# GpSimd's first and last transfers in a one-core graph layer: a drain ahead of the first gather, the first gather on an index column of its own, the last scatters in another order with one wait

## The chip, the cores and the metric

One core of a Trainium2 chip runs the whole layer. The metric is the device time of one execution in microseconds (us), as the median of several executions. One execution was also profiled; its rows are what is read below. Engines are named as the profile names them: PE is TensorE, DVE is VectorE, ACT is ScalarE, POOL is GpSimd, SP is SyncE. A "q" behind a name (POOLq) is the engine's sequencer, which reads the program, waits on semaphores and hands instructions to its engine.

## The reference, cut to what matters

x has 100,000 nodes of 128 features, and there are 25,000 edges (src, dst, 64 attributes each), sorted by dst.

```python
h = jnp.maximum(_layernorm(x, axis=-1), 0.0)
row, col = src, dst
m_in = jnp.concatenate([h[row], edge_attr_64], axis=1)
messages = jax.nn.relu(m_in @ msg_w1 + msg_b1) @ msg_w2 + msg_b2
aggregated = jax.ops.segment_sum(messages, col, num_segments=100000)
u_in = jnp.concatenate([h, aggregated], axis=1)
return x + jax.nn.relu(u_in @ upd_w1 + upd_b1) @ upd_w2 + upd_b2
```

Every node gets a dense update of its own row. A node with incoming edges gets another value, since its aggregate is not zero, and the kernel computes those rows apart.

## The kernel before, in words

The work goes in 49 groups (G = 49, LAST = 48). Group g has 2048 nodes (16 tiles of 128 rows, in xin) and 512 edges (4 chunks of 128, C = 4). Nodes are loaded in order by SP, normalised, put through the update on PE and stored to out by SP (line 362; the last group in four quarters, line 372). Edges lag one group behind: the source rows (xs) and target rows (xd) of an edge group are gathered from x by POOL with indirect DMAs of 128 rows each, four for xs and four for xd. PE and DVE form the messages, a masked running sum along the sorted edges makes the segment sums (line 888), and line 920 adds the update onto xd; it then signals v_oute. POOL scatters the four chunks of xd onto rows of out with four more indirect DMAs (`scatter`, lines 508 to 511). A scatter has to come after the dense store of the same rows.

POOL's program, the one that the change touches, runs in this order (lines 396 to 559):

- Memsets and an affine_select that make the identity matrix for PE (lines 396 to 405).
- `first_gather` (lines 407 to 416): sixteen gathers for edge groups 0 and 1. Their row numbers are in first_idx, which is made on the chip: SP loads the first 1024 of src and of dst as 16 rows of 128 (line 280), DVE casts them, PE transposes them (line 935), DVE casts them back (line 734) and signals s_first.
- A look at a flag (lines 418 to 420), with a branch around a slow path for unsorted edges that is not taken here.
- Gathers for groups 2 and 3 and then the loop over g (lines 518 to 537). Turn g gathers group g + 4 and scatters group g - 1, so a full turn has twelve indirect DMAs. At g = LAST - 1 a `pool.drain()` stands behind the scatter of group 46 (line 537). The turn g = LAST then scatters group 47.
- Line 539 waits until the scatters of every group up to 47 have landed, over the eight semaphores s_scat. A branch on `late` follows (line 541), which is not taken here. Then come the waits for the last v_oute and the last store, and the four scatters of group 48 (line 558), which use out_idx, and a wait for their landing (line 559).

```python
            for k in range(RE):
                pool.wait_ge(s_scat[k], 16 * C * (LAST // RE))
            with pool.If(late != 0):
                ...
            pool.wait_ge(v_oute, G)
            pool.wait_ge(s_store[LAST % R], 16 * (LAST // R + Q))
            scatter(LAST, out_idx)
            pool.wait_ge(s_scat[LAST % RE], 16 * C * (LAST // RE + 1))
```

ACT's program begins with a wait for s_zero (a memset of POOL, line 399), and then issues its loads of weights (lines 589 to 595).

The order on every engine is written out by hand, with semaphores between the engines.

Of the kernel before, what the change touches and what calls it, by code (L numbers as in the profile page):

```python
# [6 lines left out]
def bass_preln_gnn(  # L7
# [32 lines left out]
    i32 = mybir.dt.int32  # L40
# [6 lines left out]
    P = 128  # L47
    T = 16
    GN = P * T
    C = 4  # L50
# [3 lines left out]
    LAST = G - 1  # L54
# [4 lines left out]
    RE, EDGE_AHEAD = 8, 4  # L59
# [22 lines left out]
    with ctx:  # L82
        def sb(name, shape, dt=f32):
            return ctx.enter_context(nc.sbuf_tensor(name, shape, dt))
# [4 lines left out]
        def sem(name):  # L89
            return ctx.enter_context(nc.semaphore(name))  # L90
# [34 lines left out]
        xs = [sb(f"xs{s}", [P, C, D]) for s in range(RE)]  # L125
# [34 lines left out]
        in_idx, out_idx = sb("in_idx", [P, G, 2, C], i32), sb("out_idx", [P, G, C], i32)  # L160
        starts = sb("starts", [P, G, C])
        first_idx = sb("first_idx", [P, 2, AHEAD, C], i32)
        row_idx = sb("row_idx", [P, G, C], i32)
        o_idx = sb("o_idx", [P, C], i32)
        rank_col, src_col, dst_col = (o_idx[0:G, n:n + 1] for n in range(3))
# [17 lines left out]
        s_scat = [sem(f"s_scat{s}") for s in range(RE)]  # L183
# [20 lines left out]
        v_init = sem("v_init")  # L204
        s_raw, s_rawf, s_first_ps, s_first = sem("s_raw"), sem("s_rawf"), sem("s_first_ps"), sem("s_first")
        s_again, s_gathered, s_zero = sem("s_again"), sem("s_gathered"), sem("s_zero")
        s_wv, s_xs0 = sem("s_wv"), sem("s_xs0")
        s_ends, s_ends_ps, s_starts = sem("s_ends"), sem("s_ends_ps"), sem("s_starts")
        s_firsts, s_firsts_ps = sem("s_firsts"), sem("s_firsts_ps")
# [39 lines left out]
        def col(v):  # L249
            return v.rearrange("(n a) -> n a", a=1)  # L250
# [140 lines left out]
        def _(pool):  # L391
            def carry_wait(n=0):

                pool.tensor_tensor(out=pad[:, n:n + 1], in0=ident[0:1, 0:1], in1=ident[0:1, 0:1], op=ALU.add)
# [9 lines left out]
                               base=0, pattern=[[-1, P]], channel_multiplier=1).then_inc(s_ident, 1)  # L404
            pool.wait_ge(s_ident, 3)

            def first_gather(n, t, g, landed_sem):
                for c in range(C):
                    pool.indirect_dma_start(t[:, c, :], None, x,
                                            bass.IndirectOffsetOnAxis(first_idx[:, n, g, c:c + 1], 0)).then_inc(landed_sem, 16)  # L410

            pool.wait_ge(s_first, 1)
            first_gather(0, xs[0], 0, s_xs0)
            first_gather(1, xd[0], 0, s_src[0])
            first_gather(0, xs[1], 1, s_src[1])
            first_gather(1, xd[1], 1, s_src[1])

            pool.wait_ge(s_flag, 1)
            unsorted = pool.value_load(flags[0:1, 0:1])
            with pool.If(unsorted != 0):  # L420
# [15 lines left out]
                for b in range(SB):  # L436
# [5 lines left out]
                    with pool.Fori(0, GE) as c:  # L442
                        n = c * STEPS + 1
# [61 lines left out]
                    pool.indirect_dma_start(t[:, c, :], None, x,  # L505
                                            bass.IndirectOffsetOnAxis(in_idx[:, g, n, c:c + 1], 0)).then_inc(s_src[g % RE], 16)

            def scatter(g, table):
                for c in range(C):
                    pool.indirect_dma_start(out, bass.IndirectOffsetOnAxis(table[:, g, c:c + 1], 0), xd[g % RE][:, c, :], None,  # L510
                                            bounds_check=NODES - 1, oob_is_err=False).then_inc(s_scat[g % RE], 16)

# [5 lines left out]
            for g in range(G):  # L518
                n, old = g + EDGE_AHEAD, g + EDGE_AHEAD - RE
                if n < G:  # L520
                    if old >= 0:
                        pool.wait_ge(s_ye, 2 * old + 1)
                    gather(0, xs[n % RE], n)
                    if old >= 0:
                        pool.wait_ge(s_scat[n % RE], 16 * C * (old // RE + 1))
                        pool.wait_ge(s_keep[n % RE], 16 * (old // RE + 1))
                    gather(1, xd[n % RE], n)
                if g == 1:
                    pool.wait_ge(s_idx, 2)
                    pool.wait_ge(s_late_flag, 1)  # L530
                    late = pool.value_load(flags[0:1, 1:2])
                if g > 0:
                    pool.wait_ge(v_oute, g)
                    pool.wait_ge(s_store[(g - 1) % R], 16 * ((g - 1) // R + 1))
                    scatter(g - 1, row_idx)
                if g == LAST - 1:
                    pool.drain()
            for k in range(RE):
                pool.wait_ge(s_scat[k], 16 * C * (LAST // RE))

            with pool.If(late != 0):
                pool.wait_ge(s_store[LAST % R], 16 * (LAST // R + Q))
                for k in range(RE):
                    pool.wait_ge(s_keep[k], 16 * (LAST // RE))
                with pool.Fori(0, LAST) as g:
                    pool.tensor_copy(o_idx[:, :], out_idx[:, g, :]).then_inc(s_oi, 1)
                    pool.dma_start(xd[1][:, :, :], erow_dram[bass.ds(g * GE, GE), :].rearrange("(p c) d -> p c d", c=C)).then_inc(s_back, 16)
                    pool.wait_ge(s_back, 16 * (g + 1))
                    pool.wait_ge(s_oi, g + 1)
                    carry_wait()  # L550
                    for c in range(C):
                        pool.indirect_dma_start(out, bass.IndirectOffsetOnAxis(o_idx[:, c:c + 1], 0), xd[1][:, c, :], None,
                                                bounds_check=NODES - 1, oob_is_err=False).then_inc(s_late, 16)
                    pool.wait_ge(s_late, 16 * C * (g + 1))
                    carry_wait(1)
            pool.wait_ge(v_oute, G)
            pool.wait_ge(s_store[LAST % R], 16 * (LAST // R + Q))
            scatter(LAST, out_idx)
            pool.wait_ge(s_scat[LAST % RE], 16 * C * (LAST // RE + 1))


        @block.scalar
        def _(act):
# [15 lines left out]
            def norm_edges(e, js):  # L579

                s, n = e % 2, (e + 1) % 2
                for j in js:
# [3 lines left out]
                    if k == C - 1:  # L586
                        last.then_inc(s_ye, 1)

            act.wait_ge(s_zero, 1)
            for t, v in ((W2[:, :], msg_w2), (U1b[:, :], upd_w1[D:2 * D, :]), (b2[:, 0:1], col(msg_b2)), (b2[:, 32:33], col(msg_b2)),  # L590
                         (b2[:, 64:65], col(msg_b2))):
# [527 lines left out]
```

## Time and profile before

| what | value |
|---|---|
| time, median of 3 executions | 771.35 us (771.07 to 771.47) |
| the profiled execution's own time | 771.18 us |
| its span, first to last instruction | 769.3 us |
| PE busy | 739.5 us (96%) |
| DVE busy | 701.3 us (91%) |
| ACT busy | 694.9 us (90%) |
| POOL busy | 573.1 us (74%), 599 instructions |
| mean granted clock of TensorE | 0.991 |

The span is 1.88 us shorter than that execution's time; what lies around it is not in the trace. POOL's busy time counts an indirect DMA from its start until its descriptors are made, not until its data has landed. The idle time between two such instructions is not in it.

### The profile page before, as it was taken

How to read it: one execution, taken by the hardware profiler on the slowest of the kernel's cores; microseconds unless marked ns; L12 is line 12 of the kernel's file. 1: busy time of each engine (PE TensorE's matmuls, PEld its weight loads, DVE VectorE, ACT ScalarE, POOL GpSimd, SP SyncE). 2: the span in 40 equal slices, each digit the busy share in tenths (PEclk: the TensorE clock that was granted, in tenths of full speed). 3: DMA queues.
4: the chain of work that ended last, by engine and by line, in shares of the span. 5: the costliest groups of instructions: out<-in, count | busy, mean ns of one | idle time of the engine just before them, and what ended most of it. 6: DMA issues, size and time to landing. Idle time of an engine off the chain costs nothing.

```text
span 769.3 us, 15297 instructions
## 1 busy us (share of the span) xinstructions
PE 739.5 (96%) x4242; PEld 539.9 (70%) x4242; DVE 701.3 (91%) x2575; ACT 694.9 (90%) x1541; POOL 573.1 (74%) x599
## 2 busy tenths in 40 slices
PE   3999999999999999999999999999999999999992
PEld 2667777776777777777777677777767776777771
DVE  6899999999999999999999999999999999999961
ACT  4999999999999999999999999999999999999990
POOL 6777777777777777777777777777777777777754
PEclk9999999999999999999999999999999999999996
DMA  6776676576667657666766775767676677666440
GB/s 193 236 244 190 226 237 207 197 243 233 196 239 239 216 206 241 237 196 244 245 208 215 239 236 194 251 193 253 215 241 237 195 253 239 208 224 221 145 174 29
DMA packets 75263, 166.02 MB, mean 216 GB/s; under 512 B 39404, under 2 KB 46852, under 8 KB 62764
## 3 DMA queue, kind: packets, MB, share of 16 engines
q1 hardware_dynamic: 54924, 128.53, 48.1%
q0 software_dynamic: 18816, 36.12, 16.0%
q10 hardware_dynamic: 1440, 0.40, 0.4%
q8 instruction: 35, 0.57, 0.3%
q14 instruction: 48, 0.39, 0.2%
HBM read 90.59 MB, written 76.86 MB: 218 GB/s over the span
## 4 chain that ended last, share of the span: by engine, by line
PE 91%; issue 3%; DVE 2%; POOL 1%; DMA 1%; ACT 1%; POOLq 0%; SPq 0%; DVEq 0%; ACTq 0%
PE bP L963 22%; PE bO L973 22%; PE bT L954 17%; PE bE L973 5%; PE bP L1062 5%; PE bP L1065 5%; PE bM L1028 5%; PE bM L1026 5%; POOL out_dram L510 1%; PE bM L954 1%; PE bM L1024 1%; PE bE L967 1%; DMA xin<-in_x_dram 1%; DVE y L810 1%; DVE xin L856 0%
## 5 line engine op out<-in xcount | busy, mean ns | idle before, releaser
L510 POOL DMA_INDIRECT out_dram<-xd,row_idx x192 | 192.0, 1000 | 67.9 <-issue 67.3
L973 PEld LDWEIGHTS bO<-U,uT 128*128 128x128 f32 x1568 | 198.3, 192 | 47.2 <-issue 46.9
L505 POOL DMA_INDIRECT xs<-in_x_dram,in_idx x188 | 181.9, 967 | 57.3 <-issue 56.7
L505 POOL DMA_INDIRECT xd<-in_x_dram,in_idx x188 | 178.3, 948 | 57.3 <-issue 57.3
L973 PE MATMUL bO<-U,uT 128*128 128x128 f32 x1568 | 207.0, 275 | 0.0
L963 PE MATMUL bP<-hT,U1a 128*128 128x512 f32 x392 | 205.2, 605 | 0.0
L856 DVE TENSOR_TENSOR xin<-bO,xin 128x512 f32<-128x512 f32 x196 | 133.7, 682 | 30.4 <-PE bO L973 30.0
L742 DVE BATCH_NORM_STATS2 st<-xin 128x6 f32<-128x128 f32 x784 | 155.7, 273 | 2.2 <-DMA xin<-in_x_dram 2.2
L570 ACT ACTIVATE y<-xin,shift,rstd 128x128 f32<-128x128 f32 x348 | 149.7, 494 | 0.8 <-DVE y L810 0.8
L654 ACT ACTIVATE uT<-bP,c 128x512 f32<-128x512 f32 x196 | 133.6, 682 | 13.0 <-PE bP L963 13.0
L810 DVE TENSOR_SCALAR y<-xin,mean,rstd 128x128 f32<-128x128 f32 x436 | 127.5, 363 | 5.5 <-DVE rstd L791 0.5
L954 PE MATMUL bT<-ident,y 128*128 128x128 f32 x784 | 121.9, 279 | 4.9 <-DVE y L810 3.7
L565 ACT ACTIVATE hT<-bT 128x512 f32<-128x512 f32 x196 | 115.4, 589 | 6.2 <-PE bT L954 0.6
L954 PEld LDWEIGHTS bT<-ident,y 128*128 128x128 f32 x784 | 90.0, 142 | 42.8 <-ACT y L570 35.8
L584 ACT ACTIVATE ys<-xs,shift,rstd 128x128 f32<-128x128 f32 x196 | 80.8, 483 | 16.6 <-DVE shift L801 16.6
L584 ACT ACTIVATE yd<-xd,shift,rstd 128x128 f32<-128x128 f32 x196 | 85.5, 490 | 0.0
L963 PEld LDWEIGHTS bP<-hT,U1a 128*128 128x128 f32 x392 | 63.2, 191 | 27.6 <-issue 23.0
L807 DVE COPY bO<-c 128x512 f32<-128x512 f32 x98 | 67.6, 690 | 1.7
L888 DVE TENSOR_TENSOR_SCAN run<-mask,run,bM 128x512 f32<-128x512 bf16 x49 | 62.7, 1280 | 4.3 <-PE bM L1093 4.2
L659 ACT ACTIVATE bO<-c 128x512 f32<-128x512 f32 x96 | 58.1, 605 | 0.0
L973 PEld LDWEIGHTS bE<-U,ueT 128*128 128x128 f32 x392 | 51.4, 192 | 4.4 <-ACT ueT L721 2.6
L973 PE MATMUL bE<-U,ueT 128*128 128x128 f32 x392 | 51.9, 276 | 1.9 <-ACT ueT L721 1.9
(117 smaller groups left out, 900.2 us busy)
## 6 DMA issues: line engine op xcount, KB each, us to landing
xin<-in_x_dram SPq DMA_DIRECT2D x49, 1024.0 KB
out_dram<-xin SPq DMA_DIRECT2D x48, 1024.0 KB, 4.2
erow_dram<-xd SPq DMA_DIRECT2D x48, 256.0 KB, 4.5
ea<-in_edge_attr_dram SPq DMA_DIRECT2D x49, 128.0 KB
mask<-mask_dram SPq DMA_DIRECT2D x49, 128.0 KB, 3.3
out_dram<-xd,row_idx POOLq DMA_INDIRECT x192
xs<-in_x_dram,in_idx POOLq DMA_INDIRECT x188
xd<-in_x_dram,in_idx POOLq DMA_INDIRECT x188
```

The lines of the kernel that those rows point to most:

```text
L505: pool.indirect_dma_start(t[:, c, :], None, x, bass.IndirectOffsetOnAxis(in_idx[:, g, n, c:c + 1], 0)).then_inc(s_src[g % RE], 16)
L510: pool.indirect_dma_start(out, bass.IndirectOffsetOnAxis(table[:, g, c:c + 1], 0), xd[g % RE][:, c, :], None, bounds_check=NODES - 1, oob_ ...
L565: return nc.scalar.activation(o, i, ACT.Relu, scale=SQD)
L570: last = nc.scalar.activation(y[s][:, j, :], xin[r][:, j, :], ACT.Identity, scale=rstd[s][:, j:j + 1], bias=shift[s][:, j:j + 1])
L584: last = nc.scalar.activation(tile[s][:, k, :], t[:, k, :], ACT.Identity, scale=rstd[n][:, T + j:T + j + 1], bias=shift[n][:, T + j:T + j ...
L654: nc.scalar.activation(uT[k][:, :, :].rearrange("d c p -> d (c p)"), bP[0][:, :], ACT.Relu, bias=c1[:, 0:1]).then_inc(a_u, 1)
L742: last = nc.vector.bn_stats(st[:, j, :], t[:, k, :])
L810: return V_.tensor_scalar(y[s][:, k, :], xin[r][:, k, :], mean[s][:, k:k + 1], rstd[s][:, k:k + 1], ALU.subtract, ALU.mult)
L856: V_.tensor_tensor(out=o, in0=bO[q % 2][:, :], in1=o, op=ALU.add).then_inc(v_out, 1)
L954: last = nc.tensor.transpose(bank[:, k * P:(k + 1) * P], t, ident[:, :])
L963: mm(bP[0][:, :], U1a[:, :], h[:, :], start=True, stop=True).then_inc(p_pre, 1)
L973: last = mm(bank[:, c * D:(c + 1) * D], u[:, c, :], U2[:, :], start=False, stop=c == 3, skip_group_check=seeded)
```

## The change

Three edits, on POOL and ACT:

1. ACT's first instruction is a new load, ahead of its wait for s_zero: the first 128 entries of src into first_col, one 4-byte number in each partition. It signals s_first_col.
2. POOL drains behind the affine_select and waits for s_first_col. The first of the sixteen early gathers (chunk 0 of xs, group 0) then takes its row numbers from first_col. The other fifteen stay behind the wait for s_first.
3. The eight waits on s_scat move into the branch on `late`. Group 48's scatters go as chunks 1, 2, 3, then a wait for s_scat of group 47 alone, then chunk 0.

```diff
+        first_col = sb("first_col", [P, 1], i32)
...
-            def first_gather(n, t, g, landed_sem):
-                for c in range(C):
+            def first_gather(n, t, g, landed_sem, start=0):
+                for c in range(start, C):
...
+            pool.drain()
+            pool.wait_ge(s_first_col, 16)
+            pool.indirect_dma_start(xs[0][:, 0, :], None, x,
+                                    bass.IndirectOffsetOnAxis(first_col[:, 0:1], 0)).then_inc(s_xs0, 16)
             pool.wait_ge(s_first, 1)
-            first_gather(0, xs[0], 0, s_xs0)
+            first_gather(0, xs[0], 0, s_xs0, 1)
...
-            def scatter(g, table):
-                for c in range(C):
+            def scatter(g, table, chunks=range(C)):
+                for c in chunks:
...
-            for k in range(RE):
-                pool.wait_ge(s_scat[k], 16 * C * (LAST // RE))
-
             with pool.If(late != 0):
+                for k in range(RE):
+                    pool.wait_ge(s_scat[k], 16 * C * (LAST // RE))
                 pool.wait_ge(s_store[LAST % R], 16 * (LAST // R + Q))
...
             pool.wait_ge(v_oute, G)
             pool.wait_ge(s_store[LAST % R], 16 * (LAST // R + Q))
-            scatter(LAST, out_idx)
+            scatter(LAST, out_idx, range(1, C))
+            pool.wait_ge(s_scat[(LAST - 1) % RE], 16 * C * (LAST // RE))
+            scatter(LAST, out_idx, range(1))
             pool.wait_ge(s_scat[LAST % RE], 16 * C * (LAST // RE + 1))
...
+            act.dma_start(first_col[:, :], src[0:P].rearrange("(p a) -> p a", a=1)).then_inc(s_first_col, 16)
             act.wait_ge(s_zero, 1)
```

## Rows read from the trace of the kernel before

**Rows 1.** The page: busy time of each engine, and the chain by engine.

```profile
PE 739.5 (96%) x4242; PEld 539.9 (70%) x4242; DVE 701.3 (91%) x2575; ACT 694.9 (90%) x1541; POOL 573.1 (74%) x599
...
PE 91%; issue 3%; DVE 2%; POOL 1%; DMA 1%; ACT 1%; POOLq 0%; SPq 0%; DVEq 0%; ACTq 0%
```

**Rows 2.** Busy time by stretch, POOL alone: stretch, length, busy (instructions), clock, DMA, GB/s.

```profile
4.50:745.00 740.50, 564.10 (x580) 1.00 0.67 222
```

**Rows 3.** Timeline, POOL, from 744 us: start, length, instruction [idle before <-releaser].

```profile
744.01 0.98 POOL L510 DMA_INDIRECT out_dram<-xd,row_idx  x1 [0.30 <-issue]
754.77 0.98 POOL L510 DMA_INDIRECT out_dram<-xd,row_idx  x1 [9.78 <-issue]
...
758.63 0.98 POOL L510 DMA_INDIRECT out_dram<-xd,row_idx  x1 [0.30 <-issue]
762.03 0.98 POOL L510 DMA_INDIRECT out_dram<-xd,out_idx  x1 [2.41 <-issue]
...
765.89 0.98 POOL L510 DMA_INDIRECT out_dram<-xd,out_idx  x1 [0.30 <-issue]
```

**Rows 4.** The chain that ended last, in order of time, 744 to 770 us.

```profile
745.00 8.95 issue
...
758.63 2.25 DMA out_dram<-xd,row_idx
```

**Rows 5.** POOL's three drains, by line (L537, L82, L1108): ns, start us.

```profile
L537 POOLq DRAIN  x1: 18254/18254/18254, 735.6 to 735.6; - x1
...
L82 POOLq DRAIN  x1: 712/712/712, 768.3 to 768.3; - x1
...
L1108 POOLq DRAIN  x1: 188/188/188, 0.4 to 0.4; - x1
```

**Rows 6.** Timeline, 745 to 770 us: DVE's last instruction, which signals the last v_oute.

```profile
756.24 0.69 DVE L920 TENSOR_TENSOR xd<-bE,xd 128x512 f32<-128x512 f32 x1 [2.17 <-PE bE L973]
```

**Rows 7.** Timeline, first 9 us, all engines: what leads to the first gathers.

```profile
0.88 0.41 SPq L280 DMA_DIRECT2D run<-in_src_dram  x1
...
1.28 0.39 ACTq L592 DMA_DIRECT2D W<-in_L_gnn_msg_w_dram  x1
...
1.35 0.30 SPq L280 DMA_DIRECT2D run<-in_dst_dram  x1
...
1.70 0.29 POOL L403 TENSOR_SCALAR_AFFINE_SELECT ident<-ident 128x128 f32<-128x128 f32 x1 [0.16 <-POOL ones L401]
...
2.72 0.21 DVE L732 CAST run<-run 16x128 f32<-16x128 int32 x1 [0.75 <-DMA run<-in_dst_dram]
...
3.37 0.17 DVE L734 CAST first_idx<-bT 128x16 int32<-128x16 f32 x1 [0.44 <-PE bT L935]
...
4.50 1.13 POOL L409 DMA_INDIRECT xs<-in_x_dram,first_idx  x1 [2.51 <-DVE first_idx L734]
...
8.44 0.96 POOL L409 DMA_INDIRECT xs<-in_x_dram,first_idx  x1 [0.30 <-issue]
```

**Rows 8.** DMA issues of ACT: tensor, count, KB each, us from issue to landing.

```profile
W<-in_L_gnn_msg_w_dram ACTq DMA_DIRECT2D x1, 64.0 KB, 1.8
...
b<-in_L_gnn_msg_b_dram ACTq DMA_DIRECT2D x3, 0.5 KB, 2.9
```

**Rows 9.** Timeline, 6 to 17 us: DVE's two-tensor instructions, and a stretched gather of POOL.

```profile
7.29 0.68 DVE L822 TENSOR_TENSOR flat<-flat 49x512 f32<-49x512 int32 x1 [0.72 <-SPq L317]
7.90 0.68 DVE L823 TENSOR_TENSOR flat<-flat 49x512 f32<-49x512 int32 x1
...
15.94 0.67 DVE L844 SCALAR_TENSOR_TENSOR flat<-flat 49x512 f32<-49x512 f32 x1
15.95 1.48 POOL L409 DMA_INDIRECT xs<-in_x_dram,first_idx  x1 [0.30 <-issue]
```

**Rows 10.** Line 420's branch on POOL's sequencer; timeline, the last of the sixteen early gathers.

```profile
L420 POOLq COMPARE_BRANCH  x1: 50/50/50, 11.9 to 11.9; - x1
...
23.98 0.94 POOL L409 DMA_INDIRECT xd<-in_x_dram,first_idx  x1 [0.30 <-issue]
```

More of the change, by code:

```diff
@@ L206, in bass_preln_gnn @@
         s_again, s_gathered, s_zero = sem("s_again"), sem("s_gathered"), sem("s_zero")
+        s_first_col = sem("s_first_col")
         s_wv, s_xs0 = sem("s_wv"), sem("s_xs0")
```

## The prediction, made before the changed kernel was run

> **What bounds the kernel now.** The page comes first, and it points to PE: 96% busy, 91% of the chain [rows 1]. POOL, at 74%, looks idle for a quarter of the time. The second view, busy time by stretch for POOL alone, corrects this. Between 4.50 and 745.00 POOL ran 580 indirect DMAs in 740.50 us, 564.10 of them busy [rows 2]. The other 176.4 us over 579 gaps are 0.30 each, which is the gap that a POOL row shows where nothing is waited for ("0.30 <-issue" [rows 3]). So POOL went from its first gather to the scatter of group 46 without waiting once. Whatever shifts its start shifts 745.00 by as much.
>
> The third view is the timeline of the end, where the same engine closes the span. Its last instruction before a pause starts at 744.01. The next starts at 754.77 after 9.78 us idle, the last scatter of group 47 starts at 758.63, the first of group 48 at 762.03 after 2.41 us idle, and the last at 765.89 [rows 3]. Two pauses are left to explain. The chain shows the first as 8.95 us of "issue" from 745.00 on [rows 4]: it is the drain of line 537, taken up at 735.64 and 18.25 long [rows 5], thus over at 753.90. The second is line 539's wait: the last scatter of group 47 takes 2.25 us from its start at 758.63 until it has landed at 760.88 [rows 4], and POOL starts again 1.15 us later. PE and DVE are through by then: DVE's last addition ends at 756.24 + 0.69 = 756.93 [rows 6]. The bound of the whole is therefore POOL: its start, 580 instructions, the drain, four scatters, a wait, four scatters.
>
> **Edit 3, the end.** It removes the wait of line 539 from the path. Group 48's chunks 1, 2 and 3 need the last v_oute (756.93), the last store, and POOL itself, which is free of group 47 at 758.63 + 0.98 = 759.61. With the usual gap of 0.30 they start at 759.91, 761.20 and 762.48 (1.286 apart: 765.89 - 762.03 = 3.86 over three). Chunk 0 has its own wait, for landings that were complete at 760.88. With the 1.15 us that a restart took above it could start at 762.03, but POOL is busy until 763.46. The wait ends second and costs nothing: chunk 0 starts at 763.77 in place of 765.89. The gain is 762.03 - 759.91 = **2.12 us**. Its landing, the final drain (0.71 [rows 5], again behind eight scatters) and the closing stay as they are, and all move up by it.
>
> It needs POOL's sequencer to walk through the branch while scatters are still queued. The trace shows this once: the branch of line 420 stands behind all sixteen early gathers in the program and ran at 11.9, while the sixteenth gather started at 23.98 [rows 10]. If that cover fails and POOL must first be empty, chunk 1 starts near 759.61 + 1.15 = 760.76 and the gain is 1.27.
>
> **Edits 1 and 2, the start.** Today the first gather starts at 4.50, 0.96 after the cast that makes first_idx (3.37 + 0.17 = 3.54) [rows 7]. That cast is the end of load, cast, transpose, cast. The new path is one load. ACT can issue it when SP issues its first, 0.88, since s_zero no longer holds it. How long such a load takes to land the trace does not show for an empty queue, so I bound it. The shortest is dst's 4 KB load, issued at 1.35 and read by DVE at 2.72, thus 1.37 us. The longest is the median of the three b columns, which have the new load's very shape (128 partitions of 4 bytes) but stand behind two larger loads: 2.9 [rows 8]. Between them, at the place that the new load takes, the first of ACT's queue, is W's 1.8. I take 1.8, as the nearest in place. First_col is then there at 2.68, and with the same 0.96 the gather starts at 3.64, **0.86 us** earlier. The bounds give 2.25 and 3.78, thus 1.29 earlier and 0.24 later.
>
> The drain added in front of it starts when the affine_select is done (1.70 + 0.29 = 1.99). The two drains of POOL with little or nothing ahead of them took 0.19 and 0.71 [rows 5], so it ends at 2.2 to 2.7, under the load. Uncovered, against the earliest landing above (2.25), it would cost up to 0.4 us. The second gather then starts 0.30 after the first ends, at about 5.1, and its s_first has been there since 3.54.
>
> On ACT's queue the new load delays W's issue from 1.28 to about 0.88 + 0.41 + 0.05 = 1.34, and the nine loads behind it with it: up to 0.1 us later for PE's first weights. PE and DVE do not set the end. Their last result (756.93) plus a restart of 1.15 is 758.08, and chunk 1 will now want it at 759.91 - 0.86 = 759.05. That leaves 0.97 us of cover, and what slips beyond it is paid in full. The gathers that come earlier also reach the DMA engines earlier, beside the first load of nodes; the same 0.97 covers what that takes from PE's start.
>
> Since POOL did not wait once, the 0.86 goes through 580 instructions, and the drain of line 537 ends 0.86 earlier if its price depends on what POOL did before it (the same 580 transfers). If it ended at a fixed time instead, the start would give nothing.
>
> A rule of the Trainium skill bears on the start. The row: one gather starts at 15.95, 0.01 after DVE's L844, and takes 1.48 in place of 0.94 or 0.95; it ends 0.53 late [rows 9]. The page "SBUF — State Buffer", section "SBUF: two separate sides", says that VectorE and GpSimd share a pair of ports under an exclusive lock, that a VectorE instruction with two SBUF inputs takes it against a GpSimd instruction that reads SBUF, and that whoever starts first keeps the other out for the whole instruction. The row agrees with it. By that rule the start's sum could come out as nothing, which is the first rival.
>
> **Sum.** 2.12 + 0.86 = 2.98. The profiled span of 769.3 becomes 766.3, and its time of 771.18 becomes 768.2. The median of the runs is 771.35, 0.17 above that execution: 771.35 - 2.98 = **768.4 us**.
>
> **Rivals.**
>
> *The start gives nothing, the end gives all.* The fourth gather now starts at 8.44. At 0.86 earlier, 7.58, it falls into DVE's L822 (7.29 to 7.97), and L823 follows at once (7.90 to 8.58) [rows 9]. If a gather that starts inside such an instruction is held as the one at 15.95 was, whose 0.53 ended at 16.48 (0.13 before L844's end at 16.61), it goes on at 7.84 if it gets in between the two, or at 8.45 if it does not. The second case is today's 8.44: the whole gain of the start is gone after four gathers, and all behind stays as it is. Time: 771.35 - 2.12 = 769.2. In the first case 0.60 is left, the gather at 15.95 then starts at 15.35, ahead of L844, and saves its 0.53: 1.13 from the start, 768.1. For it: the row of 1.48. Against: it is one row, and the gather at 8.44 itself starts inside L823 and takes 0.96, hardly longer than usual. The same 769.2 comes out if the drain of line 537 ends at a fixed time.
>
> *The end gives only part*, since POOL has to run empty ahead of the branch: 1.27 in place of 2.12. With the start's 0.86 that is 769.2, without it 770.1. Against it stands the branch at 11.9.
>
> *Slower.* The new drain costs what line 537's cost. That one lasted until 753.90, which is 8.90 us after POOL's last instruction ended (744.01 + 0.98 = 745.00). If this price belongs to a drain and not to the 580 transfers ahead of it, the new drain ends at 1.99 + 8.90 = 10.89, first_col has long landed, and the first gather starts at 11.85, 7.35 late. POOL's path, 2.12 shorter at its end, comes out 5.23 later: 776.6. If line 537's drain were free in return, POOL would start group 47 at 745.00 + 7.35 + 0.87 = 753.22 (0.87 is what lies today between 753.90 and 754.77), 1.55 earlier than now, and with the 2.12 the time would be 767.7. The point from which it decides: the new drain may end 2.12 us behind 3.54, today's end of the wait, thus at 5.66; one of more than 3.7 us from 1.99 on makes the kernel slower. Against it: 0.19 and 0.71 for the other two drains [rows 5].
>
> **How the numbers follow.** Both ends gain (0.6 to 1.3 from the start): 0.50. The end alone, 769.2 with some spread: 0.30. Only part of the end, 769.2 to 770.1: 0.10. Slower by the drain: 0.04. Something unseen: 0.06, of it 0.05 about as before and 0.01 slower. A measurement of this kernel tells 0.2% from no change, 1.5 us, so faster means below 769.8: 0.50 + 0.30 + 0.07 (of the third case) = 0.87; within 0.2%: 0.03 + 0.05 = 0.08; slower: 0.04 + 0.01 = 0.05.
>
> The range has these ends. The early bound of the load and the 0.53 of the stretched gather give 1.29 + 0.53 = 1.82 from the start, 767.4. At the other end a load that lands late costs 0.24: 771.35 - 2.12 + 0.24 = 769.5, and 0.4 is added for stretched gathers that fall otherwise in the body (the difference of the highest and lowest run is 0.40): 769.9. So 767.4 to 769.9.
>
> **What would show each step.** End: no idle row between group 47's and 48's scatters but 0.30, and the last scatter 1.29 x 7 = 9.0 after the first of group 47 (11.12 now). A gap of about 1.4 there would show the branch needing an empty POOL. Start: the first gather at 3.6, the drain over by 2.7, and POOL's last row before line 537's pause ending near 744.1. A fourth gather that starts near 7.6 and takes up to 1.8, with 745.0 unchanged, is the first rival. A first gather past 10 is the slow one. The forecast is wrong as a whole if a wait other than 0.30 appears on POOL before 744, or if DVE's last addition ends later than 757.9.

## The result, and the profile after

The changed kernel takes 767.86 us in the median of five runs (767.59 to 768.60), against 771.35 before. That is 3.5 us less by the medians. The ratio of the runs is 0.9958, with a 95% interval of 0.9945 to 0.9971: 3.2 us less, and at least 2.2. The forecast was 768.4, within 767.4 to 769.9. The profiled execution is the slowest of the five (768.60, span 766.7), so its rows explain 2.6 us, less than the median moved.

The timeline of POOL in the changed kernel, start: start, length, instruction, and in brackets the idle time before it with what ended it.

```profile
3.19 1.13 POOL L416 DMA_INDIRECT xs<-in_x_dram,first_col  x1 [1.21 <-DMA first_col<-in_src_dram]
4.63 0.96 POOL L411 DMA_INDIRECT xs<-in_x_dram,first_idx  x1 [0.30 <-issue]
...
7.15 0.95 POOL L411 DMA_INDIRECT xs<-in_x_dram,first_idx  x1 [0.30 <-issue]
8.40 1.32 POOL L411 DMA_INDIRECT xd<-in_x_dram,first_idx  x1 [0.30 <-issue]
10.03 0.95 POOL L411 DMA_INDIRECT xd<-in_x_dram,first_idx  x1 [0.30 <-issue]
...
16.31 1.40 POOL L411 DMA_INDIRECT xs<-in_x_dram,first_idx  x1 [0.30 <-issue]
...
24.27 0.95 POOL L511 DMA_INDIRECT xs<-in_x_dram,in_idx  x1 [0.31 <-issue]
```

The first gather starts at 3.19 in place of 4.50 [rows 7], 1.31 earlier. The fourth, at 7.15, is 1.29 ahead of its 8.44. Then the gather at 8.40 takes 1.32 and the one at 16.31 takes 1.40, where 0.95 is usual. After the sixteen early gathers 24.27 stands against this row of the kernel before, same view:

```profile
25.23 0.98 POOL L505 DMA_INDIRECT xs<-in_x_dram,in_idx  x1 [0.31 <-issue]
```

So 0.96 of the 1.31 is left. Both stretched gathers start inside a DVE instruction that reads two SBUF tensors. The timeline of DVE in the changed kernel:

```profile
8.22 0.68 DVE L831 TENSOR_TENSOR flat<-flat 49x512 f32<-49x512 int32 x1
...
16.21 0.67 DVE L852 SCALAR_TENSOR_TENSOR flat<-flat 49x512 f32<-49x512 f32 x1
```

The gather at 8.40 loses 0.37 and goes on at 8.77, 0.13 before L831's end at 8.90. The one at 16.31 loses 0.45 and goes on at 16.76, 0.12 before L852's end at 16.88. L852 is the L844 of before [rows 9], under its new line number; it holds the eleventh gather now, where it held the tenth.

The body, busy time by stretch for POOL alone, in the changed kernel (stretch, length, busy and instructions, clock, DMA share, GB/s):

```profile
3.19:744.54 741.35, 564.83 (x580) 1.00 0.67 222
```

The 580 instructions are still without a wait. They take 741.35 where [rows 2] had 740.50. These 0.85 are the 0.35 lost in the start and 0.50 in the body. So 0.46 arrives at the end. The body's part need not come from the change. From the first gather behind the early ones to the end of group 46's scatter it takes 719.77 before and 720.26 in the changed kernel, and 719.24 to 720.26 over the profiles of all the kernels here that have no further drain in the loop. The timeline of POOL's end:

```profile
743.55 0.98 POOL L516 DMA_INDIRECT out_dram<-xd,row_idx  x1 [0.30 <-issue]
754.31 0.98 POOL L516 DMA_INDIRECT out_dram<-xd,row_idx  x1 [9.78 <-issue]
...
758.17 0.98 POOL L516 DMA_INDIRECT out_dram<-xd,row_idx  x1 [0.30 <-issue]
759.47 0.98 POOL L516 DMA_INDIRECT out_dram<-xd,out_idx  x1 [0.30 <-issue]
760.75 0.98 POOL L516 DMA_INDIRECT out_dram<-xd,out_idx  x1 [0.30 <-DMA out_dram<-xd,row_idx]
...
763.33 0.98 POOL L516 DMA_INDIRECT out_dram<-xd,out_idx  x1 [0.30 <-issue]
```

Against [rows 3], everything up to 758.17 is 0.46 earlier (743.55 for 744.01, 758.17 for 758.63). At group 48's first scatter it becomes 2.56 (759.47 for 762.03): 2.10 come from the idle row that shrank from 2.41 to 0.30. The last scatter is 2.56 earlier, and so is the span's end.

Three sequencer rows of the changed kernel, each from the view of one line (ns, start in us):

```profile
L414 POOLq DRAIN  x1: 41/41/41, 2.0 to 2.0; - x1
L543 POOLq DRAIN  x1: 17481/17481/17481, 735.9 to 735.9; - x1
L544 POOLq COMPARE_BRANCH  x1: 58/58/58, 755.7 to 755.7; - x1
```

The new drain takes 0.04. The drain of the loop's end is over at 735.95 + 17.48 = 753.43, 8.90 after POOL's last instruction (743.55 + 0.98), as before. The branch ran at 755.7, while the second of group 47's four scatters had just begun (the first of them starts at 754.31, 1.29 apart).

### The profile page after: what moved, and what is told of

Same layout as the page of the kernel before. It is cut to its first block, busy times and chain, and to the rows that moved or that the text cites. A ratio compares the mean times of both kernels' runs of the same rounds, so it can differ in the third digit from the quotient of the medians.

```text
span 766.7 us, 15294 instructions
## 1 busy us (share of the span) xinstructions
PE 739.2 (96%) x4242; PEld 539.3 (70%) x4242; DVE 701.5 (91%) x2575; ACT 695.4 (91%) x1541; POOL 573.8 (75%) x599
## 4 chain that ended last, share of the span: by engine, by line
PE 89%; issue 3%; POOL 3%; DVE 2%; DMA 1%; ACT 1%; ACTq 1%; POOLq 0%; DVEq 0%
PE bP L971 22%; PE bO L981 21%; PE bT L962 17%; PE bE L981 5%; PE bP L1070 5%; PE bP L1073 5%; PE bM L1036 5%; PE bM L1034 5%; POOL out_dram L516 2%; PE bM L962 1%; PE bE L975 1%; PE bM L1032 1%; DMA c<-in_L_gnn_upd_b_dram 1%; DVE y L818 1%; POOL xd L511 0%
## 5 line engine op out<-in xcount | busy, mean ns | idle before, releaser
L818 DVE TENSOR_SCALAR y<-xin,mean,rstd 128x128 f32<-128x128 f32 x436 | 128.5, 367 | 5.5 <-DVE rstd L799 0.5
```

The lines of the kernel that those rows point to most:

```text
L818: return V_.tensor_scalar(y[s][:, k, :], xin[r][:, k, :], mean[s][:, k:k + 1], rstd[s][:, k:k + 1], ALU.subtract, ALU.mult)
```

## The experiments

All are edits of the changed kernel unless they say otherwise, and each was timed against the kernel before on its own chip: 771.27 for the first four, 771.35 for the next four, 771.95 for the last three.

**The parts alone.** `e1_head_only` puts the end of before back:

```diff
+            for k in range(RE):
+                pool.wait_ge(s_scat[k], 16 * C * (LAST // RE))
+
             with pool.If(late != 0):
-                for k in range(RE):
-                    pool.wait_ge(s_scat[k], 16 * C * (LAST // RE))
...
-            scatter(LAST, out_idx, range(1, C))
-            pool.wait_ge(s_scat[(LAST - 1) % RE], 16 * C * (LAST // RE))
-            scatter(LAST, out_idx, range(1))
+            scatter(LAST, out_idx)
```

> The start of the change alone (the load of first_col, the drain, the first gather on it); the end as before. Theory (POOL's run of indirect DMAs is the bound, from its first gather to its last scatter): the profile after shows the first gather 1.30 us earlier and 0.96 us left after the sixteen early gathers, so the time falls by about 1.0 us, to 770.4, and every POOL row up to the drain of the loop's end stands 0.5 to 1.0 us earlier. Rival A (the end is set by PE, 91% of the chain): no change, 771.35. Rival B (the drain of the loop's end is over at a fixed time): POOL's rows before it earlier, those behind it as before, no change.

`e2_tail_only` takes the start's two edits out:

```diff
-            pool.drain()
-            pool.wait_ge(s_first_col, 16)
-            pool.indirect_dma_start(xs[0][:, 0, :], None, x,
-                                    bass.IndirectOffsetOnAxis(first_col[:, 0:1], 0)).then_inc(s_xs0, 16)
             pool.wait_ge(s_first, 1)
-            first_gather(0, xs[0], 0, s_xs0, 1)
+            first_gather(0, xs[0], 0, s_xs0)
...
-            act.dma_start(first_col[:, :], src[0:P].rearrange("(p a) -> p a", a=1)).then_inc(s_first_col, 16)
```

> The end of the change alone (the eight waits in the branch, chunks 1, 2, 3, a wait for the group ahead, chunk 0); the start as before. Theory: 2.1 us less, 769.2; the idle row of 2.41 us ahead of group 48's scatters becomes 0.30, the first gather stays at 4.50. Rival (the two parts help each other, the one being hidden without the other): clearly under or over 2.1, with the sum of this and of the start alone not 3.1 to 3.5.

Measured: the start alone 769.90 (ratio 0.9983, 0.9974 to 0.9993), 1.4 less; the end alone 769.04 (0.9971, 0.9962 to 0.9980), 2.2 less. The sum is 3.6, and both together gave 3.5. That sum is 0.1 above the 3.1 to 3.5 expected, far less than the intervals allow (each is about 0.7 us to either side). Within these the parts add up, and neither hides the other. POOL's timeline in e1, its end:

```profile
742.37 0.98 POOL L516 DMA_INDIRECT out_dram<-xd,row_idx  x1 [0.30 <-issue]
...
753.13 0.98 POOL L516 DMA_INDIRECT out_dram<-xd,row_idx  x1 [9.78 <-issue]
...
760.38 0.98 POOL L516 DMA_INDIRECT out_dram<-xd,out_idx  x1 [2.41 <-issue]
```

Here 1.64 of the start reaches 742.37 and is unchanged behind the drain (753.13 for 754.77). The drain keeps its distance to POOL's work; it does not end at a fixed time. Of that 1.64, 1.31 was gained at the first gather again, about 0.2 by less held time in the early gathers, and 0.1 in the body. In e2 the first gather did not stay at 4.50 as expected. Its rows, with the DVE instruction that holds it (two timelines, one fence each):

```profile
4.71 1.61 POOL L411 DMA_INDIRECT xs<-in_x_dram,first_idx  x1 [2.72 <-DVE first_idx L737]
...
7.88 1.45 POOL L411 DMA_INDIRECT xs<-in_x_dram,first_idx  x1 [0.30 <-issue]
```

```profile
4.62 0.68 DVE L752 TENSOR_TENSOR flat<-flat 49x512 f32<-49x512 int32 x1 [0.33 <-DMA flat<-in_dst_dram]
...
7.83 0.68 DVE L826 TENSOR_TENSOR flat<-flat 49x512 f32<-49x512 int32 x1
```

A first gather usually takes 1.13 and lost 0.48 here; the other lost 0.51. The first goes on at 5.19 and the other at 8.39, 0.11 and 0.12 before these DVE instructions end. Which gathers are held thus depends on when DVE comes to these instructions, and DVE waits for loads there.

**What the order of the last scatters hides.** `e3_wait_ahead`:

```diff
-            scatter(LAST, out_idx, range(1, C))
             pool.wait_ge(s_scat[(LAST - 1) % RE], 16 * C * (LAST // RE))
+            scatter(LAST, out_idx, range(1, C))
             scatter(LAST, out_idx, range(1))
```

> The changed kernel, but the wait for group 47's scatters stands ahead of all four scatters of group 48, chunks still 1, 2, 3, 0. Theory (the landing of group 47 is what the order hides): 2.1 us lost again, 770.0, an idle row of about 2.4 us ahead of group 48. Rival (the other seven waits and the branch that stood ahead of the scatters cost the time): stays near 767.9, the idle row under 1 us.

Measured: 769.84 (0.9982, 0.9973 to 0.9991), 2.0 above the changed kernel. POOL's timeline has the idle row back, and names the landing of group 47 as its end:

```profile
760.55 0.98 POOL L516 DMA_INDIRECT out_dram<-xd,out_idx  x1 [2.16 <-DMA out_dram<-xd,row_idx]
```

It is 0.25 shorter than the 2.41 of before. Behind the landing the kernel before still had the branch and the wait for the last v_oute to go through, from 760.9 to 761.2; in e3 the branch ran at 754.9, while scatters were queued, and the wait for v_oute is one instruction with the wait for the landing. Most of the other waits of line 539 cost nothing before either: they began at 756.2, under group 47's scatters. The landing is the price, and three scatters ahead of it cover it.

**Is POOL the bound?** `e4_late_start` delays POOL, `e7_pe_dose` delays PE:

```diff
+        dose = sb("dose", [P, 1280])
...
-            pool.drain()
             pool.wait_ge(s_first_col, 16)
+            for n in range(10):
+                pool.tensor_tensor(out=dose[:, P * n:P * (n + 1)], in0=ident[:, :], in1=ident[:, :], op=ALU.add)
+            pool.drain()
```

> The changed kernel with ten additions of 128 x 128 on POOL between the wait for first_col and the drain, into a buffer that nothing reads: the first gather starts later by D, which the trace shows (estimate 2 to 3 us). Theory: the time grows by D give or take 0.5 (gathers that meet other two-tensor instructions of DVE), as long as the last addition of DVE is no later than 1.6 us against now. Rival (PE sets the end and POOL has room): it grows by less than a third of D.

Measured: 772.48 (1.0018, 1.0009 to 1.0027), 4.6 above the changed kernel. D came out larger than estimated, as the start of POOL's timeline shows:

```profile
3.05 4.05 POOL L417 TENSOR_TENSOR dose<-ident 128x128 f32<-128x128 f32 x10 [1.06 <-DMA first_col<-in_src_dram]
8.05 1.59 POOL L419 DMA_INDIRECT xs<-in_x_dram,first_col  x1 [0.95 <-issue]
```

8.05 is 4.86 behind 3.19, and the median is 4.6 longer. In the two profiled executions 3.9 arrives at the last scatter (767.25 for 763.33), as e4's body took 1.0 less, 719.24. A third of 4.86 would be 1.6, so the rival is out: what POOL's first gather loses reaches the end, but for a spread of about 1 us on the way.

```diff
-            transposed(bT[0], quarter(0, 0)).then_inc(p_hT, 1)
+            transposed(bT[0], quarter(0, 0))
+            transposed(bT[0], quarter(0, 0)).then_inc(p_hT, 1)
```

> The changed kernel with PE's first four transposes done twice, so that PE starts about 0.9 us later. Theory (POOL bounds, the last v_oute has some 1.6 us of cover ahead of group 48's first scatter): no change, 767.9 within 0.4, with DVE's last addition up to 0.9 us later. Rival (PE bounds): 0.9 us slower, 768.8.

Measured: 768.37 (0.9961, 0.9947 to 0.9974). This is 0.5 above the changed kernel, between the two expectations, with intervals that overlap almost wholly; as a time it decides nothing. DVE's last row moved by 0.33, from 756.32 to 756.65, in the timelines of the changed kernel and of e7:

```profile
756.32 0.69 DVE L928 TENSOR_TENSOR xd<-bE,xd 128x512 f32<-128x512 f32 x1 [2.00 <-PE bE L981]
```

```profile
756.65 0.69 DVE L928 TENSOR_TENSOR xd<-bE,xd 128x512 f32<-128x512 f32 x1 [2.00 <-PE bE L981]
```

Without any dose on PE that row starts between 756.00 (e1) and 757.47 (e5), so whether the 0.9 arrived cannot be read from it either. That POOL and not PE sets the end therefore rests on e4 and on POOL's rows, not on e7.

**The drain at the start.** `e5_no_drain` leaves it out:

```diff
-            pool.drain()
             pool.wait_ge(s_first_col, 16)
```

> The changed kernel without the drain at the start. Theory (the drain takes 0.04 us at 2.02 and is over before first_col lands): no change, 767.9 within 0.4; first gather at 3.2, the drain of the loop's end still over 8.9 us behind POOL's last instruction. Rival (the drain at the start buys something later, as a shorter first gather or a cheaper later drain): slower, the first gather later than 3.4 or the later drain over more than 9.2 us behind.

Measured: 767.85 (0.9955, 0.9942 to 0.9969), the same as with it. But the start is not the expected one. POOL's timeline:

```profile
3.87 1.13 POOL L415 DMA_INDIRECT xs<-in_x_dram,first_col  x1 [1.88 <-DMA first_col<-in_src_dram]
```

The wait for first_col, line 414 in this kernel, is now an instruction of its own on POOL's sequencer:

```profile
L414 POOLq EVENT_SEMAPHORE  x1: 17/17/17, 3.0 to 3.0; - x1
```

The load took as long as with the drain (2.1 us from issue to landing, 2.0 there), and yet the gather starts 0.68 later. In the changed kernel the gather starts 0.27 after the landing at 2.92, and no separate wait is in the trace; here it starts 0.9 after the wait at 3.0. The kernel before has such a split-off wait too, the one for s_first, 0.9 ahead of its gather at 4.50:

```profile
L412 POOLq EVENT_SEMAPHORE  x1: 17/17/17, 3.6 to 3.6; - x1
```

The traces record on which semaphore each instruction waits. In e5 and in the kernel before, the gather carries the wait for the identity matrix, and the wait for its row numbers is the one split off. In the changed kernel the drain carries the wait for the identity, and the gather the one for first_col. So the drain takes one of two waits over; that a gather has room for one only is inferred. In time it paid nothing here: e5's fifth gather met no DVE instruction, and its profile was level with the changed kernel's after the sixteen early gathers (24.30 for 24.27).

**The held gathers.** `e8_dve_later` moves one of DVE's two-tensor instructions:

```diff
-            V_.tensor_tensor(out=same_next, in0=d_cur, in1=d_next, op=ALU.is_equal).then_inc(s_idc, 1)
...
+            V_.tensor_tensor(out=same_next, in0=d_cur, in1=d_next, op=ALU.is_equal).then_inc(s_idc, 1)
             dve.wait_ge(s_idc, 4)
```

> The changed kernel with one comparison of DVE (same_next, two tensors of 49 x 512, 0.68 us) moved from 8.2 us to behind DVE's first normalised tiles, near 16 us, where DVE waits for a load. Theory (a gather that starts inside a DVE instruction with two SBUF tensors is held until that ends): the gather near 8.40 takes 0.95 in place of 1.32, so POOL keeps 1.30 us there instead of 0.92; near 16 to 17.5 one gather can meet the moved instruction or the one behind it and be held up to 0.45. Time 0.2 to 0.8 lower than the changed kernel, 767.1 to 767.7. Rival (the stretched gathers have another cause, as DMA queues): the fifth gather still takes about 1.3, time as the changed kernel.

Measured: 768.02 (0.9954, 0.9940 to 0.9967), no gain. The timeline of POOL, then of DVE:

```profile
7.49 1.36 POOL L411 DMA_INDIRECT xs<-in_x_dram,first_idx  x1 [0.30 <-issue]
9.16 0.94 POOL L411 DMA_INDIRECT xd<-in_x_dram,first_idx  x1 [0.30 <-issue]
...
16.65 1.95 POOL L411 DMA_INDIRECT xs<-in_x_dram,first_idx  x1 [0.30 <-issue]
```

```profile
7.34 0.68 DVE L830 TENSOR_TENSOR flat<-flat 49x512 f32<-49x512 int32 x1 [1.05 <-SPq L319]
...
15.73 1.11 DVE L818 TENSOR_SCALAR y<-xin,mean,rstd 128x128 f32<-128x128 f32 x4
16.76 0.41 DVE L847 TENSOR_TENSOR c_rest<-c_rest,c_mid 65x256 f32<-65x256 f32 x1
17.09 0.67 DVE L848 TENSOR_TENSOR flat<-flat 49x512 f32<-49x512 int32 x1
```

The fifth gather takes 0.94 in place of 1.32, but that is no test of the move. It starts at 9.16, late because two gathers ahead of it were held (the fourth, at 7.49, by L830, the comparison that stayed), and by then the moved instruction would have been over where it stood, at about 8.63 (L830's end at 8.02 and the 0.61 by which L831 ends later in e7, below). The gather at 16.65 starts in the last of L818's four, 0.11 ahead of L847, is held through L847 and L848, which follow without a gap, and goes on at 17.65, 0.11 before L848's end at 17.76. It lost 1.00.

Two such instructions back to back do not always act as one. E7 shows the other case, again POOL, then DVE:

```profile
7.51 1.18 POOL L411 DMA_INDIRECT xs<-in_x_dram,first_idx  x1 [0.31 <-issue]
```

```profile
7.18 0.68 DVE L830 TENSOR_TENSOR flat<-flat 49x512 f32<-49x512 int32 x1 [0.86 <-SPq L319]
7.79 0.68 DVE L831 TENSOR_TENSOR flat<-flat 49x512 f32<-49x512 int32 x1
```

This gather lost 0.23 and went on at 7.75, 0.11 before L830's end at 7.86: it got in ahead of L831. What makes e8's case another is open.

**What a drain costs.** Four kernels vary the drain behind the last groups. `e6_mid_drain` adds one at group 24:

```diff
-                if g == LAST - 1:
+                if g in (LAST // 2, LAST - 1):
                     pool.drain()
```

> The changed kernel with one more drain in the middle of the loop, at group 24, in addition to the one at group 47. Theory 1 (a drain's price goes with the transfers since the last drain, about 15 ns each of 580): the middle one stands some 4.7 us (about 310 transfers) and the last one 4.1 to 4.3 (about 270), the time stays within 1 us of 767.9 as POOL's path has the same sum. Theory 2 (a price for every drain that has transfers ahead): 8.9 us each, the time grows by about 8.9 or more where PE then waits too. Theory 3 (the price is for something at the end of the program alone): the middle drain under 1 us, the last 8.9, time as before.

Measured: 775.77 (1.0061, 1.0047 to 1.0075), 7.9 above the changed kernel. The two drains by line, and from POOL's timeline the last scatter ahead of each:

```profile
L543 POOLq DRAIN  x2: 23351/23818/24286, 405.7 to 736.2; - x2
```

```profile
420.13 0.98 POOL L516 DMA_INDIRECT out_dram<-xd,row_idx  x1 [0.30 <-issue]
...
750.66 0.98 POOL L516 DMA_INDIRECT out_dram<-xd,row_idx  x1 [0.30 <-issue]
```

None of the three theories fits whole: the middle drain is over 7.92 after POOL's last instruction, with 328 transfers ahead of it, the last one 8.88 after, with 252 since the middle one. So the price neither goes with the number of transfers nor belongs to the program's end.

`e9_no_last_drain` takes the loop's drain out, `e10_landed_drain` waits ahead of it until group 46 has landed, `e11_two_drains` has one behind group 45 and one behind group 46:

```diff
-                if g == LAST - 1:
-                    pool.drain()
```

> The changed kernel without the drain behind group 46's scatter; the one at the start stays. The program's closing drain then stands behind 588 transfers that have all landed. Theory A (8 to 9 us is the price of a drain behind transfers that have not landed): the closing drain takes about 0.7, group 47's scatters start when their v_oute comes (near 749.7 in place of 754.3), group 48's at about 757.9, and the time falls by about 1.6, to 766.3. Theory B (the price is for many transfers since the last drain): the closing drain takes about 8.9 and the time grows by about 6.8, to 774.7.

```diff
                 if g == LAST - 1:
+                    pool.wait_ge(s_scat[(LAST - 2) % RE], 16 * C * ((LAST - 2) // RE + 1))
                     pool.drain()
```

> The changed kernel with a wait for the landing of group 46's scatters ahead of the drain behind them. Theory A (price for transfers that have not landed): the drain is over about 0.7 after the landing, near 747.5, the time falls by about 1.6, to 766.3. Theory B (price for many transfers since the last drain): it ends 8.9 after the landing, the time grows by about 2.3, to 770.1.

```diff
-                if g == LAST - 1:
+                if g >= LAST - 2 and g < LAST:
                     pool.drain()
```

> The changed kernel with a drain behind group 45's scatter as well as the one behind group 46's; between the two are four transfers, which have not landed when the second is taken up. Theory A: both take 8 to 9 us from POOL's last instruction, the time grows by about 9, to 777. Theory B: the first 8.9, the second under 1; the time grows by about 1.7, to 769.6.

Measured: e9 776.18 (1.0053, 1.0039 to 1.0067), e10 770.10 (0.9975, 0.9966 to 0.9984), e11 770.17 (0.9977, 0.9968 to 0.9986). Against the kernel before on their own chip these are 4.2 more, 1.9 less and 1.8 less; the changed kernel is 3.5 less on its own. So they stand about 7.7, 1.6 and 1.7 above the changed kernel, where theory B had 6.8, 2.3 and 1.7. All three go its way. The drains by line, of e9, e10 and e11:

```profile
L82 POOLq DRAIN  x1: 8883/8883/8883, 765.3 to 765.3; - x1
```

```profile
L544 POOLq DRAIN  x1: 8883/8883/8883, 745.4 to 745.4; - x1
...
L82 POOLq DRAIN  x1: 705/705/705, 766.6 to 766.6; - x1
```

```profile
L543 POOLq DRAIN  x2: 4900/14518/24136, 723.6 to 750.0; - x2
```

In e9 the closing drain takes 8.88 although every transfer has landed; in e10 the loop's drain takes the same 8.88 from the landing on. In e11 the second drain, behind four transfers only, is over at 750.03 + 4.90 = 754.93, 1.45 behind POOL's last instruction. The first one, behind 576, is over 8.6 behind POOL's last instruction (738.20 + 0.98). With 8 transfers a drain takes 0.7, with 252 or more 7.9 to 8.9, and not by their number: 8.88 with 252, 7.92 with 328, 8.6 with 576, 8.90 with 580. What lies between 8 and 252 was not tried, and why some are cheaper is open, as is what the drain does in that time.

E9 shows besides who is next behind the drain. POOL's timeline names DVE's addition as what ends both idle rows:

```profile
750.06 0.98 POOL L516 DMA_INDIRECT out_dram<-xd,row_idx  x1 [6.42 <-DVE xd L926]
...
759.06 0.98 POOL L516 DMA_INDIRECT out_dram<-xd,out_idx  x1 [4.15 <-DVE xd L926]
```

DVE's addition ends at 758.25 there, and the scatter starts 0.81 later. With that step the changed kernel could start group 48's scatters at 757.82 as far as DVE is concerned (756.32 + 0.69 + 0.81), 1.65 before POOL does, and e5 at 758.97 (757.47 + 0.69 + 0.81), 0.45 before. A further gain on POOL of more than that would end at DVE's addition.

No experiment gave a kernel that is clearly faster than the changed one.

## Why the prediction was right, point by point, and where it was not

- *POOL bounds the whole.* Shown: e4's 4.86 us at POOL's first gather cost 4.6, and no POOL row waits between the first gather and the drain, before or after (every gap is 0.30 or 0.31).
- *The end, 2.12.* Shown: 2.10 in the profile, 2.2 in e2. The branch ran with scatters still queued, so the rival of a partial gain did not happen. E3 shows that it is group 47's landing that is covered.
- *The start, 0.86.* The size was off in two of its terms, which partly cancelled. The load took 2.05 from issue to landing (0.87 to 2.92), where I took 1.8. It also seems to delay SP's loads: DVE's first cast starts at 3.06 to 3.20 in the eleven kernels with it, at 2.72 and 2.92 in the two without, so s_first came at 3.90 in place of the 3.54 that I kept. POOL did not feel it (second gather at 4.63, 0.30 after the first). The step from signal to gather took 0.27, where I carried over 0.96. Together 1.31 at the first gather, above even the early end of my bounds. I priced the restart by the only row of before, in which the wait stood as an instruction of its own; e5, without the drain, has that price again (0.9). I counted the drain as a cost to be covered, and it was worth 0.68 at the first gather. What came of the 1.31 differs: 0.46 at the end in this profile, 1.64 in e1's, 1.4 in e1's median. That the total of 2.98 lies so near the measured 3.5 is partly luck, as what arrives of the start varies by more than the 0.86 itself.
- *The rival of held gathers.* The mechanism is real, and I had the place right within one: the fourth gather passed free at 7.15, the fifth was held for 0.37 by the second of the two instructions I named. The same rule explains why the gather at 8.44 of before lost nothing, which I had put against it: it started 0.02 before DVE's instruction let go (8.58 less 0.12). Of the two cases that I left open, a gather that gets in between the two instructions is the common one (e7). The rule of the Trainium skill ("SBUF — State Buffer", section "SBUF: two separate sides") holds in the six gathers shown, of four kernels, the one of [rows 9] among them: each went on 0.11 to 0.13 before the recorded end of the DVE instruction, while the rule has it blocked for the whole of it. Over all thirteen profiles twenty early gathers lost 0.2 or more, and each of them went on 0.10 to 0.13 before the end of such an instruction. An addition of which one input is in PSUM held none: in e5 a gather starts at 25.55, 0.13 into line 863's, and takes 0.94. Recorded starts within 0.13 of each other do not tell who was first: e8's gather at 16.65 was held by an instruction that starts 0.11 after it, and in e1 a gather at 4.63, 0.04 into one, was not held.
- *0.4 for the body.* The body took 0.50 back in the profiled run and gave 0.1 in e1. Between the 2.6 of the profiled executions and the 3.5 of the medians lie 0.9: 0.17 is the profiled execution of before being under its median, and 0.74 the changed kernel's being above its own. The loss of 0.50 may be most of the latter, but no other execution of this kernel was traced.
- *The drain at the loop's end moves with POOL.* Shown: 8.90 after POOL's last instruction in both kernels.
- *The slower rival.* The new drain took 0.04. My reason, that the price belongs to the transfers ahead of a drain, was half right: it needs transfers, but 252 cost as much as 580 (8.88 and 8.90).

## What to carry to other kernels

An engine that is 74% busy can be the bound: look at the gaps between its instructions before its share. If every gap is the same 0.3 us, as here, it never waited, and what its first instruction loses or gains reaches its end, but for what single instructions are held on the way. Where a wait has to stay, give the engine independent work of the same kind ahead of it, at least as long as the landing it waits for.

## What the runs showed that was not expected

- A drain on POOL behind 252 or more indirect DMAs takes 7.9 to 8.9 us, landed or not; behind eight it takes 0.7 and with none ahead 0.04. In this kernel its place at the loop's end is worth about 7.7 us (e9).
- A gather that carries its own wait starts 0.27 after the signal; with the wait as a separate instruction ahead of it, 0.9. A drain that takes over the other wait makes the difference (e5).
- Which gathers are held differs from profile to profile, as DVE's start does (its L757 begins at 5.02 in the changed kernel and its twin L752 at 4.62 in e2). The five runs of the changed kernel lie 1.0 apart; how much of that is held gathers was not measured.
